# Score products of the exponentials in row groups of 32, two chunks of heads in turn

**Profiler page.** One profiled execution on the slowest core, in us unless ns is written; L12 is line 12 of the kernel. 1 busy time (PEld: TensorE's weight loads), 2 busy tenths in 40 slices (PEclk: granted clock), 3 DMA queues, 4 the chain that ended last, 5 costly groups with the idle time before them and its releaser, 6 DMA issues. The chain is left out here.

```text
span 157.9 us, 2004 instructions; the slowest of 8 cores (154.8 to 157.9 us)
## 1 busy us (share of the span) xinstructions
PE 114.3 (72%) x575; PEld 73.3 (46%) x583; DVE 100.5 (64%) x335; ACT 75.5 (48%) x169; POOL 38.1 (24%) x52
## 2 busy tenths in 40 slices
PE   0900788798599979897899895538519688359993
PEld 0300354353355555436665683435317244147672
DVE  5086939854963875939876799699685160446251
ACT  3300211245036376799487898699932104116500
POOL 1130499369750008300300045000001200100000
PEclk9999999999969999999999998558995999955999
DMA  5998649930000000000000000000000000000001
GB/s 131 225 314 256 218 136 199 389 119 0 4 0 0 0 0 0 4 2 0 2 0 4 0 0 0 0 0 2 2 0 0 6 0 0 0 0 0 0 4 33
DMA packets 7482, 8.10 MB, mean 51 GB/s; under 512 B 454, under 2 KB 6670, under 8 KB 7439
## 3 DMA queue, kind: packets, MB, share of 16 engines
q1 hardware_dynamic: 6271, 6.41, 13.9%
q0 software_dynamic: 672, 1.29, 3.4%
q10 hardware_dynamic: 528, 0.26, 0.6%
HBM read 7.83 MB, written 0.13 MB: 50 GB/s over the span
## 5 line engine op out<-in xcount | busy, mean ns | idle before, releaser
L612 ACT ACTIVATE unread_a<-TAB,npv 128x512 bf16<-128x512 f32 x38 | 26.8, 710 | 0.0
L525 ACT ACTIVATE XT<-bank 128x512 f32<-128x512 f32 (+1 forms) x10 | 5.5, 551 | 29.9 <-PE bank L647 29.9
L994 DVE TENSOR_REDUCE mx<-bank 128x16 f32<-128x512 f32 x18 | 12.0, 684 | 9.6 <-PE bank L688 9.6
L1206 DVE TENSOR_SCALAR_CACHE_REDUCE unread_d<-TAB,pv 128x512 bf16<-128x512 f32 x26 | 17.9, 739 | 0.3 <-ACT TAB L604 0.3
L547 ACT ACTIVATE PT<-bank 128x512 f32<-128x512 f32 (+1 forms) x20 | 11.0, 555 | 12.4 <-PE bank L723 4.5
L647 PE MATMUL bank<-W,XN 128*128 128x128 f32 x36 | 7.6, 331 | 12.7 <-DVE XN L376 12.7
L425 POOL TENSOR_SCALAR vare<-mv 128x4 f32<-128x4 f32 (+1 forms) x10 | 2.9, 290 | 52.4 <-DVE mv L971 52.4
L444 POOL TENSOR_TENSOR XB<-X,W 128x512 f32<-128x512 f32 (+1 forms) x5 | 5.9, 1179 | 39.9 <-DVE X L1040 25.0
L376 DVE TENSOR_SCALAR XN<-X,mv,rstd 128x128 f32<-128x128 f32 x36 | 10.1, 347 | 6.4 <-issue 3.9
L835 PE MATMUL bank<-idle 128*128 128x512 bf16 x37 | 12.3, 470 | 2.3 <-DVE unread_d L1206 2.0
L647 PEld LDWEIGHTS bank<-W,XN 128*128 128x128 f32 x36 | 5.1, 152 | 16.9 <-DVE XN L376 8.4
(11 more groups left out here) (168 smaller groups left out, 257.1 us busy)
## 6 DMA issues: line engine op xcount, KB each, us to landing
wdn<-in_w_down SPq DMA_DIRECT2D x2, 512.0 KB
W<-in_weights SPq DMA_DIRECT2D x1, 974.0 KB, 14.4
X<-in_x SPq DMA_DIRECT2D x3, 256.0 KB, 10.9
TAB<-in_w_up SPq DMA_DIRECT2D x1, 682.0 KB, 10.2
wup_hi<-in_w_up POOLq DMA_DIRECT2D x1, 682.0 KB, 10.7
wup_hi<-in_w_up POOLq DMA_DIRECT2D x1, 576.0 KB, 11.6
wup<-in_w_up SPq DMA_DIRECT2D x1, 576.0 KB, 8.6
wdn<-in_w_dn SPq DMA_DIRECT2D x1, 576.0 KB, 9.8
```

The costliest lines, as they stand in the source:

```text
L612: act.activation(unread_a[:, n % UNREAD, :], TAB[:, S * b:S * b + S], ACT.Sign, bias=npv[:, a:a + 1], scale=BELOW_ONE, accum_out=ranks[:, ...
L994: dve.tensor_reduce(mx[:, t0 + j, :], bank[k][:].rearrange("p (h k) -> p h k", h=H), AX_X, ALU.max)\
L1206: dve.tensor_scalar(unread_d[:, n % UNREAD, :], TAB[:, S * b:S * b + S], pv[:, s:s + 1], None, ALU.is_gt, ALU.add, accum_out=ranks[:, b, s ...
```

**Old kernel.**

- time, median of 3 runs: 161.46 us (160.6 to 162.9)
- the profiled execution: 159.72 us, span of its slowest core 157.9 us
- spans of the 8 cores: 154.8 to 157.9 us
- granted TensorE clock, mean by core: 0.891 to 0.945
- TensorE products busy: 114.3 us (72%)
- TensorE weight loads busy: 73.3 us (46%)
- VectorE busy: 100.5 us (64%)
- ScalarE busy: 75.5 us (48%)
- GpSimd busy: 38.1 us (24%)
- 20 products each of `scores`, lines 711, 712, 713: 11.1, 7.7 and 7.7 us busy
- 20 exponentials, line 547: 11.0 us busy, 12.4 us idle ahead of them

**Reference program.**

```python
x = x + tanh(g_xattn[0]) * L0_xattn(layernorm(x), ctx, ctx, mask0)   # softmax(q k^T / sqrt(8)) v, then Wo
x = x + tanh(g_ffn[0])   * L0_ffn(layernorm(x))                      # 8 experts, each takes its top 256 tokens
x = x + tanh(g_xattn[1]) * L1_xattn(ctx, layernorm(x), mask1)        # softmax(q k^T / sqrt(8)) v, then W_o
x = x + tanh(g_ffn[1])   * L1_ffn(layernorm(x))                      # 16 routed experts, top 4, and 2 shared
```

**Modification.** The keys are placed a second time, in `KC_hi` and `KC_lo`: for each batch 128 columns instead of 512, in which rows 32c to 32c+31 (the four heads of chunk c) hold that chunk's block. `K_hi` stays for the maxima, `K_lo` is gone. VectorE places the first layer's chunk keys for all four batches at once, after batch 0's `K_hi`; GpSimd places the second layer's. `scores` takes the chunks in two pairs; a product contracts 32 rows, at `tile_position=(32 * c, 0)`, and the two chunks of a pair take turns, each in its own bank. Both banks of a pair are waited for ahead of its first product. The stage lists are unchanged.

```diff
--- before.py
+++ after.py
@@ -54,7 +54,7 @@
 
 W_COLS = {}
 _at = 0
-for _n, _w in (("ident", 128), ("cols", 4), ("gates", 4), ("headcol", H), ("ctxT", B * SK), ("wk0", D),
+for _n, _w in (("ident", 128), ("cols", 4), ("gates", 4), ("headcol", H), ("chunkcol", HC), ("ctxT", B * SK), ("wk0", D),
                ("wq0", D), ("wv0", D), ("ones_blk", 32),
                ("rows", 4 * D + E0), ("mask_rows", H * SK // 2), ("shift_rows", H * SK // 2), ("ident16", 64),
                ("wo0", D), ("wo1", D), ("wk1", D), ("wv1", D), ("wq1", D), ("wr0", E0),
@@ -248,7 +248,9 @@
 
         Q_hi, Q_lo = sb("Q_hi", [128, DEPTH, S], F32R), sb("Q_lo", [128, DEPTH, S], F32R)
         kcol, kcol_hi = sb("kcol", [128, 2, B * SK]), sb("kcol_hi", [128, 2, B * SK])
-        K_hi, K_lo = sb("K_hi", [128, B + 1, H * SK], F32R), sb("K_lo", [128, B + 1, H * SK], F32R)
+        K_hi = sb("K_hi", [128, B + 1, H * SK], F32R)
+
+        KC_hi, KC_lo = sb("KC_hi", [128, B + 1, HC * SK], F32R), sb("KC_lo", [128, B + 1, HC * SK], F32R)
         ctx4 = sb("ctx4", [128, B, HC * SK])
         VB = [sb("VB0", [128, B * NC, 32]), sb("VB1", [128, NC, 32])]
 
@@ -333,6 +335,7 @@
         var_done = {key: sem("var_done{}_{}".format(*key)) for key in nth_ln}
         rstd_done = {key: sem("rstd_done{}_{}".format(*key)) for key in nth_ln}
         xn_done = [sem(f"xn_done{n}") for n in range(len(nth_ln))]
+        chunk_keys_done = [sem("chunk_keys_done0"), sem("chunk_keys_done1")]
         keys_done, q_hi_done = [sem(f"keys_done{b}") for b in range(B + 1)], sem("q_hi_done")
         nm_done, rs_done, xb_done = sem("nm_done"), sem("rs_done"), sem("xb_done")
         vec_chain = sem("vec_chain")
@@ -361,10 +364,19 @@
         def place_keys(eng, layer, b):
 
             at = keys_at(layer, b)
-            for out, col in ((K_hi, kcol_hi), (K_lo, kcol)):
-                eng.tensor_tensor(out[:, at, :].rearrange("p (h k) -> p h k", h=H), spread(w("headcol"), 2, SK),
-                                  spread(col[:, layer, SK * b:SK * b + SK], 1, H), ALU.mult)\
-                    .then_inc(keys_done[at], 1)
+            eng.tensor_tensor(K_hi[:, at, :].rearrange("p (h k) -> p h k", h=H), spread(w("headcol"), 2, SK),
+                              spread(kcol_hi[:, layer, SK * b:SK * b + SK], 1, H), ALU.mult)\
+                .then_inc(keys_done[at], 1)
+
+        def place_chunk_keys(eng, layer):
+
+            batches = 1 if layer else B
+            at = slice(keys_at(layer, 0), keys_at(layer, 0) + batches)
+            for out, col in ((KC_hi, kcol_hi), (KC_lo, kcol)):
+                eng.tensor_tensor(out[:, at, :].rearrange("p b (a k) -> p b a k", a=HC),
+                                  spread(spread(w("chunkcol"), 1, batches), 3, SK),
+                                  spread(col[:, layer, 0:SK * batches].rearrange("p (b k) -> p b k", b=batches), 2, HC),
+                                  ALU.mult).then_inc(chunk_keys_done[layer], 1)
 
         def normalise_on(eng, a, b):
             n = nth_ln[(a, b)]
@@ -460,6 +472,7 @@
                     is_read(pool, PQ, "K", 1)
                     split_keys(pool, 1, link)
                     place_keys(pool, 1, 0)
+                    place_chunk_keys(pool, 1)
                 elif part == 1:
 
                     pool.wait_ge(tanh_done, 1)
@@ -490,7 +503,7 @@
                     rstd_of(a, b)
                 if name == "KP":
 
-                    pool.wait_ge(keys_done[0], 2)
+                    pool.wait_ge(keys_done[0], 1)
                     place_keys(pool, 0, b)
                 if name == "XB":
                     x_plus_bias(a, b)
@@ -678,7 +691,7 @@
                 n, at = nth_att[(layer, b)], keys_at(layer, b)
                 pe.wait_ge(q_hi_done, n + 1)
                 if j == 0:
-                    pe.wait_ge(keys_done[at], 2)
+                    pe.wait_ge(keys_done[at], 1)
                     pe.wait_ge(mask_done[(layer, b)], 1)
                     pe.wait_ge(w_in[MASKING], 16)
                 k = SM0 + j % 2
@@ -703,25 +716,30 @@
                 s = 128 * layer_tiles(layer)
                 n, at = nth_att[(layer, b)], keys_at(layer, b)
                 is_read(pe, PQ, "Q", layer, b)
-                for c in range(NC):
-                    k = ST0 + c % 2
-                    may_fill(pe, k, "ST", layer, b, c)
-                    r = slice(128 * c, 128 * c + 128)
-                    o = bank[k][:, 0:s]
-                    pe.matmul(o, K_hi[:, at, r], Q_hi[:, n % DEPTH, 0:s], start=True, stop=False)
-                    pe.matmul(o, K_lo[:, at, r], Q_hi[:, n % DEPTH, 0:s], start=False, stop=False)
-                    pe.matmul(o, K_hi[:, at, r], Q_lo[:, n % DEPTH, 0:s], start=False, stop=False)
-                    if c == 0:
+                pe.wait_ge(chunk_keys_done[layer], 2)
+                for pair in (range(0, 2), range(2, 4)):
+
+                    for c in pair:
+                        may_fill(pe, ST0 + c % 2, "ST", layer, b, c)
+                    for keys, q, first in ((KC_hi, Q_hi, True), (KC_lo, Q_hi, False), (KC_hi, Q_lo, False)):
+                        for c in pair:
+                            g = slice(32 * c, 32 * c + 32)
+                            pe.matmul(bank[ST0 + c % 2][:, 0:s], keys[g, at, :], q[g, n % DEPTH, 0:s], start=first,
+                                      stop=False, tile_position=(32 * c, 0))
+                    if pair[0] == 0:
                         is_read(pe, TP, "NT", layer, b)
-                    if layer == 0:
-                        fill(k)(pe.matmul(o, w16("shift_rows")[:, r], shift[0][:, b, :],
+                    for c in pair:
+                        k, r = ST0 + c % 2, slice(128 * c, 128 * c + 128)
+                        o = bank[k][:, 0:s]
+                        if layer == 0:
+                            fill(k)(pe.matmul(o, w16("shift_rows")[:, r], shift[0][:, b, :],
+                                              start=False, stop=True))
+                            continue
+
+                        pe.matmul(o, w16("mask_rows")[:, r], shift[1][:, b, :],
+                                  start=False, stop=False)
+                        fill(k)(pe.matmul(o, w16("max_rows")[:, r], shift[1][:, b, :],
                                           start=False, stop=True))
-                        continue
-
-                    pe.matmul(o, w16("mask_rows")[:, r], shift[1][:, b, :],
-                              start=False, stop=False)
-                    fill(k)(pe.matmul(o, w16("max_rows")[:, r], shift[1][:, b, :],
-                                      start=False, stop=True))
 
             def attend(layer, b):
 
@@ -1251,6 +1269,7 @@
                     is_read(dve, PQ, "K", 0)
                     split_keys(dve, 0, link)
                     place_keys(dve, 0, 0)
+                    place_chunk_keys(dve, 0)
                 elif name == "M0":
                     mask_to_rows(0, b)
                 elif name == "V":
@@ -1358,6 +1377,7 @@
         "last_weights": on_rows(1 + on_act_of[-1].astype(f32)),
         "rank_limits": on_rows((TOPK0 - 1 - 0.5 * S * on_act_of.sum(0)).astype(f32)),
         "headcol": (p // DK == c[:, :H]).astype(f32),
+        "chunkcol": (p // DK % HC == c[:, :HC]).astype(f32),
         "ones_blk": (p // SK == c[:, :HC * DK] // DK).astype(f32),
         "mask_rows": bits16(key_rows), "shift_rows": bits16(key_rows + max_rows), "max_rows": bits16(max_rows),
         "ident16": bits16(p == c),
```

**Outcome.** Change in run time: +3.4%.

The changed kernel takes 166.55 us (median of 4 runs, 165.1 to 167.5), the kernel before took 162.18 us beside it (4 runs). The ratio is 1.0345, with a 95% interval of 1.0275 to 1.0414: slower by 3.5%, about 5.6 us; the medians over all runs lie 4.4 us apart. In some executions of every kernel here a few cores, or a whole die, run longer at a lower granted clock, and ratios and intervals leave such executions out, while medians, lowest times and spans are given over all of them.

A forecast was written before the change was run, and what follows sets the result against it. The prediction took TensorE to be paced by issue in the score stages, one 512-column product per 0.24 us. It summed 161.46 - 0.5 (wide stages) - 0.2 (256-column stage) = 160.8 us, range 158.8 to 163.0 us.

The forecast's parts named there:

- 3.4 us instead of 3.8: TensorE per wide score stage: first pair 1.2 us, rest of the two exponentials about 0.95, second pair 1.2.
- a gain of 0.5 us: Four wide score stages save 1.2 to 1.6 us of TensorE; a third counted, as TensorE also waits for VectorE.
- Side by side: Score products in different row groups run concurrently, a pair of chunks taking 1.2 us instead of 1.9; seen only for column groups.
- The joint wait: Between the pairs of a score stage: second pair waits until both banks are read out, two exponentials, about 0.95 us remaining.
- The stage of 256 columns: Narrower score stage: gains perhaps 0.2 us, and already waited 0.23 us for the readout.
- The price of losing the concurrency: If row groups run one after another, the second pair takes 1.9 us, not overlapping the first pair's exponentials.
- way to the other side: Row groups run one after another: each wide stage about 1 us longer, 164.5 us; slower by over 2% given 0.07.
- VectorE and GpSimd: VectorE's added work falls into its wait for GpSimd, and GpSimd's savings are idle time: no gain or loss counted.
- The extra placement: VectorE's added placement of keys, 0.7 us, falls into the 2.5 us in which it waited for GpSimd.

**Why the prediction was wrong.**

The forecast was 160.8 us (158.8 to 163.0), a little under the 161.46 us of the kernel before, and no change beyond 2% as the likeliest. Measured were 166.55 us against 162.18 us of the kernel before beside it: slower by 3.5%.

**The main cause is TensorE's clock.** Score products that use 32 of the array's rows, with a wait for ScalarE between the pairs, no longer hold the granted clock up. Its mean from 30 to 90 us fell from 0.989 to 0.889, with 19 of 48 stretches of 10 us (six on each of the eight cores) below 0.9 instead of 2, and what runs at the lower level takes twice as long (the products with the values of a batch 1.71 us instead of 0.88). Most of the loss lies there: with the wait filled by idle products of all 128 rows the clock came back to 0.975 and 0.990 (two executions), and the median of the eight cores' spans from 4.7 us above the kernel before to 0.9 above it. The slowest core, and so the time, came back less far, to medians of 163.6 and 163.0 us (lowest 159.3 and 160.2) beside 161.9 and 161.4, since single cores still fell. With the same filler at 32 rows the kernel took 164.1 us, ratio 1.022, its median core 2.9 us above.

**The step that failed** is the one that took each product of the changed stage at 0.24 us, "3.4 us instead of 3.8", and from there a gain of 0.5 us. That duration comes from rows at full clock, and the forecast had no term for the clock, though the change takes three quarters of the rows from 12 of the 16 products of a wide stage and opens a wait of 1 us in its midst. Two things in the kernel before could have warned. On the profiled core its own second score stage already had steps of 0.43 us (45.08 to 45.51) behind a stretch in which TensorE had waited 1.50 us for VectorE:

```profile
42.44 0.38 PE L697 MATMUL bank<-W,nm 128*32 128x128 bf16 x4 [1.50 <-DVE nm L1003]
...
45.08 0.63 PE L712 MATMUL bank<-Q_hi,K_lo 128*128 128x512 f32 x1
45.51 0.63 PE L713 MATMUL bank<-Q_lo,K_hi 128*128 128x512 f32 x1
```

And the code spends idle products, in eight places, that compute nothing.

**Side by side: right.** Two products in different row groups started per 0.23 us, which was open. The Trainium skill, "TensorE: Matmul & The Clock Gate", Part 3, has products in distinct row groups run concurrently, 3.07 times as fast for four; here two ran in the step of one, which agrees, and four were not tried.

**The stage at full clock: the gain was forecast too large.** Forecast were 3.4 us against 3.8 for each of the four wide stages. With the filler, at full clock, they took 3.70, 3.70, 4.04 and 3.95 us, to the next product behind them, against 3.66, 3.94, 4.68 and 3.90 in the kernel before (medians of the eight cores). Two gained nothing and two gained 0.24 and 0.64 us: about 0.8 us together, where 1.2 to 1.6 were forecast. The joint wait came as said, 1.05 to 1.11 us where the clock stayed up. The time from the first pair to the second was forecast at 2.15 us and is 2.55 in the first stage (core 1 of the changed kernel: first product at 29.90, shift product at 30.79, exponentials from 31.22 to 32.30, second pair at 32.45). What the forecast did not count are the steps of 0.33 us around the change from 32-row to 128-row products, 0.43 us from the start of the shift product to the first exponential, and 0.15 us from the last exponential to the next product. The stage of 256 columns in the second layer was to gain 0.2 us and lost 0.2 (2.75 us before, 2.94 after where the clock stayed up): its wait for the readout grew from 0.23 to 0.68 us.

**The price of losing the concurrency: right in kind.** The prediction's way to the other side was that row groups run one after another, each stage about 1 us longer, 164.5 us in all; four stages of 1 us would be 4 us, and 164.5 has room for 3. That did not happen. In the kernel before with only the pairs and the joint waits added, all 128 rows in use, the stages took 1.2 us longer, one of them 0.5, and the kernel 166.9 us. That the changed kernel takes nearly this time is a coincidence of two causes: in one kernel the clock stayed up (0.993) and TensorE had more to do, in the other the reverse.

**VectorE and GpSimd: right.** The extra placement fell into VectorE's wait for GpSimd, which shrank from 2.5 to 1.9 us on the profiled core. GpSimd's busy time fell from 38.1 to 34.9 us, and this saved nothing that can be seen.

**What was tested and did not hold.** That the joint wait alone lowers the clock: with that wait and all 128 rows the clock stayed at 0.993. That taking the joint wait away brings the time back: with 32-row products one after the other, each waiting for its own bank, the kernel took 175.2 us, and with only the second pair apart 170.0 us, both at a lower clock than the changed kernel (0.842 and 0.873, beside 0.889); the second of these also loses the side-by-side products of the second pair, so it does not tell the two apart. And that 32-row products lower the clock whatever stands beside them: with full-row filler they did not, but for single cores.

**Open** is how the chip weighs rows against idle time, and why single cores still fell in the filled kernel, as core 0 from 80 to 90 us at 0.50. These falls, the longest one of the changed kernel's slowest core (80.0 to 93.5 us) and one of the kernel before (74.0 to 81.0) began in the stretch from 74 to 80 us, which lies ahead of the fourth score stage or at its start. So not every fall stands right behind score products of 32 rows, though the changed kernel has 21 falls and the kernel before 2.

**What to carry to other kernels.**

Before packing small products into row groups, see whether TensorE's granted clock is held up by those very products: the packing saves steps and uses fewer rows, and the lower clock is paid by everything behind it, not only by the stage that was changed. Read the granted clock by stretches beside the times of each variant; two kernels of 167 us had opposite causes here. Two alternating banks that are waited for together no longer alternate: a pair must save more than the readout of one bank. And compare all stages of a kind: the first one alone showed no gain at full clock, the third gained 0.64 us.

**What the runs showed of the hardware.**

- Two 32-row products of 512 columns in different row groups and banks start in one step of 0.23 us; one alone takes the same step. The Trainium skill says the second too, in "TensorE: Matmul & The Clock Gate", "Why this matters for your kernels": a single product of 32 rows takes the time of one of 128. The trace agrees.
- The number of rows in use bears on the granted clock: fillers of 128 and of 32 rows, equal in number, width and place, gave 157.5 and 159.5 us on the median core (clock 0.975 and 0.990 against 0.946), and 32-row products one after the other lowered the clock (0.842) without a wait in the stage.
- A change between 32-row and 128-row products costs about 0.13 us each time: a chunk with two such changes took 1.21 us, one without 0.95 (512 columns, no wait in either).
- TensorE idle for 1.05 us in each score stage did not lower the clock (0.993) as long as the products around it used all rows.
- The filler products that held the clock up multiplied a tile of zeros.
